# Patch embedding of a vision tower: tiles 2 to 7 in three rounded terms, with the V projections moved ahead of the first Q and K

### What is the reference?

```python
# patches: 1024 tokens x 768 features;  W: 256 x 768
h = einsum('bnf,of->bno', patches, W) + b + pos_emb          # patch embedding
h = h + attention0(layernorm(h))     # 16 heads of 64; q, k, v = x @ Q_w, K_w, V_w (+ bias)
h = h + ffn0(layernorm(h))           # quantised to small floats
h = h + attention1(layernorm(h))
h = h + ffn1(layernorm(h))           # int8
```

### What was edited?

Tiles 0 and 1 stay in fp32. For tiles 2 to 7 ScalarE rounds the token weights and the patches, VectorE subtracts to get the remainders, and TensorE does hi by hi, hi by lo and then lo by hi. VectorE's order at the start is new, the second half's slots are emptied after all six weight pieces, and V 2 and V 3 each come earlier in the first pass.

```diff
-            order += [(p, "v", 0), (p, "v", 1), *qk(p, 0, 1), (p, "v", 2), *qk(p, 2, 3)]
+            order += [(p, "v", 0), (p, "v", 1), (p, "v", 2), *qk(p, 0, 1), (p, "v", 3), *qk(p, 2, 3)]
...
+        patch_lo = over("patch_lo", [P, KF, TOKENS], "early")
...
+        tok_hi = chunked(spare, 0, 3)
+        tok_lo = chunked(spare, KF * D, 2) + chunked(unused, KF * D, 1)
+        patch_hi = [None, chunked(unused, 0, 3), chunked(unused, 3 * PIECE, 3), chunked(spare, (KF + 4) * D, 3)]
...
             def embed(s):
...
+                for part in ("hi", "lo"):
+                    if part == "lo" and s == HALVES * D_OUT - 1:
+                        pe.wait_ge(consts, 1)
+                        turn("first", 1)
+                    for g in range(KF // 2):
+                        if part == "hi":
+                            pe.wait_ge(tok_lo_ready, g + 1)
+                            pe.wait_ge(patch_hi_ready, 3 * (s - 1) + g + 1)
+                        else:
+                            pe.wait_ge(patch_lo_ready, 3 * (s - 1) + g + 1)
                         for e in range(2):
...
+                            for k in range(2):
+                                if part == "hi":
+                                    x = patch_hi[s][g][:, k, e * P:(e + 1) * P]
+                                    pe.matmul(slot[:, e, 0:D], x, tok_hi[g][:, k, :], start=(g + k == 0), stop=False)
+                                    pe.matmul(slot[:, e, 0:D], x, tok_lo[g][:, k, :], start=False, stop=False)
+                                else:
+                                    mm = pe.matmul(slot[:, e, 0:D], patch_lo[:, 2 * g + k, i * P:(i + 1) * P],
+                                                   tok_hi[g][:, k, :], start=False, stop=(2 * g + k == KF - 1))
...
                 project_v(p, 0)
                 if p == 0:
                     project_v(p, 1)
+                    project_v(p, 2)
                     project_qk(p, 0)
                     project_qk(p, 1)
-                    project_v(p, 2)
+                    project_v(p, 3)
                     scores(p, 0)
...
+            def round_tok(g):
+                for k in (2 * g, 2 * g + 1):
+                    act.wait_ge(loaded[f"tok_w{k}"], 16)
+                act.activation(tok_hi[g], tok_w[:, 2 * g:2 * g + 2, :], ACT.Copy).then_inc(tok_hi_ready, 1)
+
+            def round_patches(s, g):
+                act.wait_ge(loaded[f"patches1_{g}" if s == 1 else f"patches{s}"], 16)
+                act.activation(patch_hi[s][g], patches[:, 2 * g:2 * g + 2, 2 * s * P:2 * (s + 1) * P], ACT.Copy)\
+                    .then_inc(patch_hi_ready, 1)
...
-            dve.wait_ge(tokb_ready, 1)
+            def split_tok(g):
+                dve.wait_ge(tok_hi_ready, g + 1)
+                dve.tensor_tensor(tok_lo[g], tok_w[:, 2 * g:2 * g + 2, :], tok_hi[g].bitcast(F32),
+                                  ALU.subtract).then_inc(tok_lo_ready, 1)
+
+            def split_patches(s):
+                cols = slice(2 * s * P, 2 * (s + 1) * P)
+                for g in range(KF // 2):
+                    ks = slice(2 * g, 2 * g + 2)
+                    dve.wait_ge(patch_hi_ready, 3 * (s - 1) + g + 1)
+                    dve.tensor_tensor(patch_lo[:, ks, cols], patches[:, ks, cols], patch_hi[s][g].bitcast(F32),
+                                      ALU.subtract).then_inc(patch_lo_ready, 1)
...
+            for g in range(KF // 2):
+                split_tok(g)
+            dve.wait_ge(tokb_ready, 1)
             embed(0, 0)
+            split_patches(1)
+            split_patches(2)
             embed(0, 1)
             for emptied in slot_emptied:
                 dve.wait_ge(emptied, 1)
             token_stats(0, 0, HT)
             statistics(0)
+            split_patches(3)
             split_lo(0, pieces[0])
             normalise(0, 0)
             split_lo(0, pieces[1])
-            embed(1, 0)
             split_lo(0, pieces[2])
             for i in range(HT):
                 split_x(i)
+            dve.wait_ge(slot_full[0], HALVES)
             split_lo(0, pieces[3])
-            embed(1, 1)
+            dve.wait_ge(slot_full[1], HALVES)
             split_lo(0, pieces[4])
             split_lo(0, pieces[5])
+            embed(1, 0)
+            embed(1, 1)
             dve.wait_ge(loaded["bqkv0"], 16)
             dve.tensor_scalar(bq8[0][:, :], bqkv[0][:, 0:PAIRS], DH ** -0.5, None, ALU.mult).then_inc(setup, 1)
```

More of the change, by code:

```diff
@@ L77, in uses_of_a @@
         if p == 0:
-            order += [(p, "v", 0), (p, "v", 1), *qk(p, 0, 1), (p, "v", 2), *qk(p, 2, 3)]
+            order += [(p, "v", 0), (p, "v", 1), (p, "v", 2), *qk(p, 0, 1), (p, "v", 3), *qk(p, 2, 3)]
         else:
-            order += [(p, "v", 0), (p, "v", 1), *qk(p, 2, 3), (p, "v", 2)]
-        order += [(p, "v", 3), *qk(p, 4, 5), (p, "v", 4), (p, "o", 0), (p, "o", 1)]
+            order += [(p, "v", 0), (p, "v", 1), *qk(p, 2, 3), (p, "v", 2), (p, "v", 3)]
+        order += [*qk(p, 4, 5), (p, "v", 4), (p, "o", 0), (p, "o", 1)]
         order += [(p, "v", 5), *qk(p, 6, 7), (p, "v", 6)]
@@ L186, in build, with chunked @@
         raw = [work[:, :], early[:, 0:KD * 3 * HDIM]]
+        patch_lo = over("patch_lo", [P, KF, TOKENS], "early")
+        unused = wqkv[:, LO, :, :].rearrange("p k n -> p (k n)")
+        spare = w1[:, :, :, :].rearrange("p a k n -> p (a k n)")
+        def chunked(flat, first, count):
+            return [flat[:, first + g * 2 * D:first + (g + 1) * 2 * D].rearrange("p (k n) -> p k n", n=D)
+                    for g in range(count)]
+        tok_hi = chunked(spare, 0, 3)
+        tok_lo = chunked(spare, KF * D, 2) + chunked(unused, KF * D, 1)
+        patch_hi = [None, chunked(unused, 0, 3), chunked(unused, 3 * PIECE, 3), chunked(spare, (KF + 4) * D, 3)]
         hq = work[:, 6 * HALF:8 * HALF].bitcast(FP8).rearrange("p (f n) -> p f n", f=KH)
@@ L276, in build @@
         tokb_ready = sem("tokb_ready")
+        tok_hi_ready = sem("tok_hi_ready")
+        tok_lo_ready = sem("tok_lo_ready")
+        patch_hi_ready = sem("patch_hi_ready")
+        patch_lo_ready = sem("patch_lo_ready")
         loaded = {}
@@ L530, in project_v @@
                 c, i = n // HT, n % HT
-                if p == 0 and n < 2:
+                if p == 0 and n < HT:
                     pe.wait_ge(lo_ready, 2)
@@ L668, in int8_product, with embed_first @@
                 mm.then_inc(act_full, 1)
+            def embed_first():
+                slot, full = d_use(("embed", 0))
+                for k in range(KF):
+                    pe.wait_ge(loaded[f"tok_w{k}"], 16)
+                    pe.wait_ge(loaded[f"patches0_{k}"], 16)
+                    for i in range(2):
+                        mm = pe.matmul(slot[:, i, 0:D], patches[:, k, i * P:(i + 1) * P],
+                                       tok_w[:, k, :], start=(k == 0), stop=(k == KF - 1))
+                mm.then_inc(full, 1)
@@ L721, in attention @@
                 scores(p, 1)
-                project_v(p, 3)
+                if p > 0:
+                    project_v(p, 3)
                 project_qk(p, 4)
@@ L771, in _ @@
             warm_up()
-            for s in range(HALVES * D_OUT):
+            embed_first()
+            for s in range(1, HALVES * D_OUT):
                 embed(s)
@@ L943, in attention @@
                 if p == 0:
+                    empty_v(p, 2)
                     round_w1()
@@ L946, in attention @@
                     empty_qk(p, 0, 1)
-                    empty_v(p, 2)
+                    empty_v(p, 3)
                     round_wo0()
@@ L958, in attention @@
                     empty_v(p, 2)
-                empty_v(p, 3)
+                if p > 0:
+                    empty_v(p, 3)
                 empty_qk(p, 4)
@@ L1010, in round_w2 @@
                 act.activation(w2q[:, :, :], w2[:, :, :], ACT.Copy, saturate=False).then_inc(w2_ready, 1)
+            def round_tok(g):
[7 more added lines that the diff above has]
+            for g in range(KF // 2):
+                round_tok(g)
+            for s in range(1, HALVES * D_OUT):
+                for g in range(KF // 2):
+                    round_patches(s, g)
             pieces = INIT_ORDER[0]
```

### What did one profiled run look like?

How to read it: one execution, slowest core, us unless ns; L and a number is a source line. 1 busy time by engine, 2 the same in 40 slices (tenths; PEclk the granted TensorE clock), 3 DMA queues, 4 the chain that set the end, 5 groups by cost and what they waited for, 6 DMA issues and landing times.

```text
span 305.3 us, 7845 instructions
## 1 busy us (share of the span) xinstructions
PE 287.3 (94%) x3371; PEld 239.8 (79%) x3374; DVE 220.8 (72%) x436; ACT 161.7 (53%) x286; POOL 98.1 (32%) x108
## 2 busy tenths in 40 slices
PE   8999989999889999999999799999998999999932
PEld 7788778889688888898888678788887888878921
DVE  0069789999549888970688899988834949868283
ACT  1037793764633457836467644475753445776141
POOL 3010420306333203545142540021733310759313
PEclk9999999999999999999999999999999999999995
DMA  5999500000000000400470000000000000001102
GB/s 181 302 397 412 178 3 2 2 3 0 4 0 2 0 2 3 130 13 2 159 289 0 0 3 1 2 2 2 2 2 2 0 2 0 2 3 36 36 0 69
DMA packets 9281, 17.19 MB, mean 56 GB/s; under 512 B 1440, under 2 KB 6944, under 8 KB 8736
## 3 DMA queue, kind: packets, MB, share of 16 engines
q1 hardware_dynamic: 9248, 16.71, 15.2%
HBM read 15.66 MB, written 1.05 MB: 55 GB/s over the span
## 4 chain that ended last, share of the span: by engine, by line
PE 70%; DVE 17%; ACT 6%; issue 2%; SPq 2%; DMA 1%; POOL 1%; DVEq 0%; ACTq 0%
PE banks L513 40%; PE banks L575 5%; PE dslot L609 5%; PE dslot L621 4%; PE dslot L553 4%; PE dslot L610 4%; DVE pt L1301 4%; DVE work L1267 4%; PE dslot L693 3%; PE dslot L682 2%; SPq L332 2%; DMA early<-patches_dram 1%; POOL xt L374 1%; PE dslot L643 1%; PE banks L494 1%
## 5 line engine op out<-in xcount | busy, mean ns | idle before, releaser
L513 PE MATMUL banks<-xt,wqkv 128*128 128x512 f32 x384 | 92.0, 394 | 0.7 <-POOL xt L374 0.6
L513 PEld LDWEIGHTS banks<-xt,wqkv 128*128 128x128 f32 x384 | 71.6, 188 | 17.4 <-POOL xt L374 0.9
L513 PE MATMUL banks<-wqkv,xt 128*128 128x512 f32 x192 | 51.0, 403 | 0.0
L1301 DVE STREAM_TRANSPOSE pt<-work 32x512 f32<-32x512 f32 x64 | 45.0, 703 | 1.2
L513 PEld LDWEIGHTS banks<-wqkv,xt 128*128 128x128 f32 x192 | 34.9, 188 | 8.1
L420 POOL TENSOR_TENSOR ot_lo<-early,ot_hi 128x512 fp32r<-128x512 f32 x16 | 20.5, 1300 | 62.2 <-ACT ot_hi L867 62.2
L420 POOL TENSOR_TENSOR ot_lo<-ot_full,ot_hi 128x512 fp32r<-128x512 f32 x14 | 17.9, 1300 | 53.5 <-ACT ot_hi L867 53.5
L1267 DVE TENSOR_TENSOR work<-dslot,alibi 32x512 f32<-32x512 f32 x32 | 22.0, 687 | 16.9 <-PE dslot L553 16.0
L610 PE MATMUL dslot<-wo_lo,ot_hi 128*128 128x256 f32 x128 | 30.6, 279 | 0.0
L1267 DVE TENSOR_TENSOR work<-dslot,keep 32x512 f32<-32x512 f32 x32 | 22.0, 687 | 10.3 <-PE dslot L553 9.4
L366 POOL TENSOR_TENSOR rstd<-veps,mhalf 128x4 f32<-128x4 f32 (+1 forms) x9 | 9.5, 1054 | 60.3 <-DVE veps L1093 60.3
(11 more groups left out here) (127 smaller groups left out, 504.3 us busy)
## 6 DMA issues: line engine op xcount, KB each, us to landing
work<-wqkv_dram SPq DMA_DIRECT2D x6, 512.0 KB, 9.6
early<-wqkv_dram SPq DMA_DIRECT2D x6, 512.0 KB, 5.0
ot<-w_dram SPq DMA_DIRECT2D x2, 1024.0 KB, 13.9
early<-patches_dram SPq DMA_DIRECT2D x2, 768.0 KB, 7.9
wo<-wo_dram SPq DMA_DIRECT2D x1, 1024.0 KB, 14.6
early<-wo_dram SPq DMA_DIRECT2D x1, 1024.0 KB, 8.8
early<-tok_w_dram SPq DMA_DIRECT2D x6, 128.0 KB, 2.9
early<-patches_dram SPq DMA_DIRECT2D x6, 128.0 KB, 3.1
```

The lines of the kernel that those rows point to most:

```text
L513: mm = pe.matmul(out, lhsT(a, k), rhs(b, k), start=((k, a, b) == terms[0]), stop=((k, a, b) == terms[-1]))
L1301: last = dve.transpose(pt[rows, q % 2, :, near], S[rows, q % 2, :, :])
```

### What were the times without the change?

| | |
|---|---|
| time, median of 3 | 307.85 us |
| profiled execution, own time | 307.42 us |
| span of the profile | 305.3 us |
| TensorE matmul busy | 287.3 us (94%) |
| VectorE busy | 220.8 us (72%) |
| ScalarE busy | 161.7 us (53%) |
| mean granted TensorE clock | 0.985 |
| one fp32 embedding matmul | two records in the trace |
| first V projection starts on TensorE | 27.35 us |
| 24 matmuls of the projections (four products), from 38.81 us | 5.78 us |
| `normalise` of the first half on VectorE ends | 23.4 us |
| end of the transposes in the last embedding step, after which 12 records remain | 24.94 us |
| first weight piece starts on ScalarE (its load has landed) | 19.83 us |

### What was expected?

TensorE was taken to bound the start from about 10 us, VectorE close behind; first scores 3.5 us later, nearly all reaching the end, gave 307.85 + 3.3 = about 311.2 us. Predicted: 311.0 us, range 308.6 to 312.8 us.

### Faster or slower?

Run time went up by 0.73%.

The changed kernel took 310.52 us, the median of 5 runs (310.3 to 310.59), beside 308.39 us for the kernel before in the same comparison (5 runs, 307.61 to 308.72). The ratio is 1.0073, 95% interval 1.0056 to 1.0089: slower by 1.7 to 2.7 us.

What follows compares the result with a forecast made beforehand.

Steps and rivals of the forecast that it cites:

- TensorE's saving: In the embedding: 36 fp32 matmuls at 15.5 us become 108 rounded ones at 13.0 us, so TensorE sheds about 2.5 us.
- VectorE's added work delays the normalised half: At the start: VectorE's twelve subtractions, about 0.65 us each, make the normalised half about 2.6 us late, V 1.2 us late.
- The bank wait: At K: scaled bias behind both slot emptyings, near 34.8 us; ScalarE frees the first bank late, TensorE loses about 0.9 us.
- One more V: Before the scores of unit 0: one more V projection, 1.45 us, precedes them.
- That the delay reaches the end whole: Pass end: VectorE's softmax runs unbroken, TensorE already waited 1.2 us; nearly all of the scores' 3.5 us delay adds, 3.3 us.

### Why was the prediction right, with three terms off in size?

The forecast was slower, 311.0 us with a range of 308.6 to 312.8; measured were 310.52 us, slower by 0.73% (0.56 to 0.89%). The rise itself was forecast larger than it is: 3.2 us above 307.85 us, where it measures 1.7 to 2.7 us. That the time comes within 0.5 us of the forecast is in part luck, as the kernel before took 308.39 us in this comparison, 0.5 us more than the forecast started from.

**The main cause.** The kernel became slower because the scores of unit 0 in the first attention pass start later. From them VectorE's softmax runs through four units, with one gap of 0.70 us for ScalarE's exponential, and releases TensorE's product with V of unit 3, and the end follows. In the traces of before and after the scores start at 37.72 and 40.88 us, that product at 81.60 and 84.77, and the spans are 305.3 and 308.5. In eight traces of eight kernels the span is the start of those scores plus 267.6 or 267.7 us. Most of the delay comes from two things behind the embedding: one more V projection ahead of the scores, and the scaled bias that ScalarE needs before it empties its first bank. They lengthen the way from the start of V to the scores from 10.37 to 12.68 us. With both undone and the rounded embedding kept it is 10.53 us, and the kernel took 308.31 us, 0.23% (0.11 to 0.36%) above the kernel before.

**TensorE's saving.** The step said that rounded terms save TensorE about 2.5 us. Its busy time fell by 1.6 us (287.3 to 285.7), a sum in which overlapping records count differently, so it doesn't measure the saving exactly. By the rows the size holds: 0.43 us against three times 0.12, over 36 matmuls, is 2.5 us. What mattered holds too, that it does not reach the end: TensorE waited 1.15 us for rounded patches, 0.62 us for remainders, 1.07 us for the normalised half and 1.15 us for a bank, none of which it did before. The Trainium skill ("FP8 and Floating Point Precision", TensorE Precision Notes) says that true fp32 takes four passes through the array; if a rounded term is one such pass, three of them save a quarter, an estimate from that page. The traces show a little less: 0.43 us for an fp32 matmul of 256 columns is 3.6 times the 0.12 us of one rounded term, so three terms save a sixth.

**VectorE's added work delays the normalised half.** Predicted was 26 us in place of 23.4, with TensorE waiting; measured are 25.50 us and a wait of 1.07 us. That is 2.1 us late in place of 2.6; the first half's statistics started 1.8 us late and not 2. Without the nine subtractions on the patches it was ready at 24.27 us, and the kernel took 309.34 us, 0.50% (0.32 to 0.68%) above the kernel before in place of 0.73%. Right in kind. V was put at 28.6 us, 1.2 us late; it started at 28.20 us, 0.85 us late, and about 0.5 us is what the kernel with order and bias undone leaves for it. This is the first mis-sized term. The trace of before also showed a rather early execution: it took 307.42 us, where later medians of the same kernel are 307.8 us and more, so times set against its rows carry some 0.4 us too much.

**The bank wait.** Predicted 0.9 us of waiting at K, because the scaled bias stands behind both slot emptyings near 34.8 us. The bias came at 34.19 us and TensorE waited 1.15 us. With the bias alone moved ahead, the wait was gone and the way from V to the scores fell by 1.33 us; the kernel took 309.92 us, 0.61% (0.41 to 0.80%) above the kernel before, which leaves the gain in time unsettled. So this term, too, was mis-sized, and to the other side: it offset part of the two others.

**One more V.** Predicted 1.45 us later scores. Alone, on the kernel before, the new order lengthened the way from V to the scores by 1.04 us and the kernel took 308.93 us, 0.27% (0.13 to 0.40%) longer. The second mis-sized term: the extra V also covers about 0.4 us in which TensorE would wait for the last weight pieces' low parts. The order was thus of some use, but less than it costs.

**That the delay reaches the end whole.** This rested on one wait of 1.2 us of TensorE on VectorE at the end of the pass and on an unbroken run of VectorE before it. The run has one gap, 0.70 us for ScalarE's exponential of the last unit, in the trace before as in the one after, so it adds no delay. The step held in every trace: the product with V of unit 3 follows the first scores by 43.87 to 43.89 us in all eight. TensorE gets the moved V back after the scores; only VectorE doesn't, and VectorE decides. With only the order put back the kernel took 309.13 us (0.44%, 0.27 to 0.62%, above the kernel before in place of 0.73%) although TensorE's work was the same.

**What stays open.** How much of the last half microsecond of the embedding is VectorE's subtractions and how much ScalarE's rounding, which held the first weight piece until 20.67 us in one trace (19.83 us before the change), was not separated. Without the subtractions TensorE waited 2.0 us for rounded patches, and V started at 26.97 us, only 0.4 us ahead of the kernel before. Nor did any run move the load of the positional embedding, for which VectorE idles 4.03 us ahead of its subtractions, or those of the patches. The parts add up to about 2.8 us (2.3 for the way from V to the scores and 0.5 for V itself), the timed difference is 1.7 to 2.7 us, and the two kernels' traces differ by 3.2 us.

### What carries over to other kernels?

Work taken from the busiest engine by giving new work to the one that releases it is worth only what the second engine has spare just there: VectorE was busy 72% over the whole span, and 16.4 of the 20 us between 14 and 34 us, which 3 us more filled up. When a product is moved ahead of another, ask which engine's chain begins behind the one that is pushed back: TensorE got the moved V back, VectorE's softmax never did. And a small instruction that another engine needs first, such as a scaled bias, belongs ahead of the large ones beside it.

### What was not expected of the hardware?

The loads decide where the start of the kernel falls, by more than the change moves it: tiles 4 and 5 could be rounded from 15.18 us in one execution and from 16.68 us in another, with the same loads issued in the same order. V started at 27.35 and at 26.61 us in two kernels whose work up to there is the same. Which load it was can be read from the traces: in three kernels with the rounded embedding V starts 14.18 or 14.19 us behind VectorE's first addition of the token bias (at 13.67 to 14.20 us), for which the positional embedding has to be loaded; in two others, in which tiles 4 and 5 were rounded only from 16.59 and 16.68 us, V starts 12.39 us behind that. Behind the first scores nothing of this is left: the rest of the kernel, 267.6 us long, repeated within 0.1 us over eight traces. A single pair of profiles therefore overstates or understates a change in the first stage by about a microsecond, while distances within a trace do so far less.
